# Gather order, last-batch buffers, constant products and ScalarE's queries by head in a language-model tower

## The edit

- GpSimd gathers the rows of batch 1 first, does that batch's bias and layer-norm factors, and gathers batches 2 and 3 behind that. The loads of the attention and expert weights wait for the rows of batch 1.
- The last batch has result buffers of its own: a new one for oS, and the tanh buffer for ogT. Its mean squares go to banks 0 and 1 and stand ahead of the output projection of batch 2; VectorE's `first_normalised` stands ahead of that batch's `add_outputs`. ScalarE does its last halves of weights at the end.
- The queries by head are made by ScalarE, as a copy with the mask column as scale, behind `values_out`; VectorE's version goes. In the head `layernorm(1)` stands ahead of the gates, and `scores(0, 0)` ahead of the transposes of batch 1.
- `keep_busy` puts products of two constants, whose result nobody reads, at points where TensorE waits: 12 at the end of linear attention, 14 before the last router, 6, 3, 4 and 9 in routing, and 9 before the first expert tile.

```diff
+def keep_busy(eng, s, bank, n):
+    for _ in range(n):
+        eng.matmul(s.psum[:, bank, 0:P], s.const("ident"), s.const("upto"), start=True, stop=True)
...
-    th = ar.take(T), ar.take(T)
+    th = ar.take(KC, T)
+    last_oS = more.take(KC, T)
+    oS_of = lambda b: last_oS if b + 1 == B else oS
+    ogT_of = lambda b: th if b + 1 == B else ogT
-    SP, MSQ, Y, Y_LAST = 6, (7, 6), (7, 6), (4, 5)
+    SP, Y, Y_LAST = 6, (7, 6), (4, 5)
+    msq_bank = lambda b, k: k if b + 1 == B else 7 - k
...
         deviations(0)
-        s.gather_tokens(eng, range(TT, NT))
+        s.gather_tokens(eng, range(TT, 2 * TT))
         add_bias(1)
         deviations(1)
+        s.gather_tokens(eng, range(2 * TT, NT))
         carried_queries(0)
...
     @block.sync
     def _(eng):
+        eng.wait_ge(s.rows_in[1], 16 * TT)
         s.load_attention_weights(eng)
...
+        def queries_by_head(b):                                    # ScalarE
+            eng.wait_ge(sem["qd"], b + 1)
+            for j in range(HPG):
+                m = eng.activation(qx[:, b % 2, j, :, :], qd, ACT.Copy, scale=c("headmask")[:, j:j + 1])
+                m.then_inc(sem["qx"], 1)
...
         def results_out(b):
             eng.wait_ge(sem["oT"], b + 1)
-            if b:
+            if 0 < b < B - 1:
                 eng.wait_ge(sem["og"], b * KC)
...
         def squares(b):
-            if b:
+            if b + 1 == B:
+                eng.wait_ge(sem["sg"], B * KC)
+            elif b:
                 eng.wait_ge(sem["yp"], b * 2)
...
         exponentials(0)
         values_out(0, 1)
+        queries_by_head(0)
         tanh(0, 0)
...
             if pre:
                 values_out(p + 1, 0)
                 values_out(p + 1, 1)
+                queries_by_head(p + 1)
             high_half(4 * p + 1)
-            high_half(4 * p + 2)
+            if pre:
+                high_half(4 * p + 2)
             results_out(p)
-            high_half(4 * p + 3)
             if pre:
+                high_half(4 * p + 3)
                 tanh(p + 1, 0)
                 tanh(p + 1, 1)
             squares(p)
...
         one_over_rms(B - 1)
+        high_half(X * KC - 2)
+        high_half(X * KC - 1)
...
         def scores(b, t):                                          # TensorE
             if t == 0:
-                eng.wait_ge(sem["qx"], b + 1)
+                eng.wait_ge(sem["qx"], (b + 1) * HPG)
+                eng.wait_ge(sem["kst"], b + 1)
...
         gates(0, 1)
+        scores(0, 0)
         transposes(1, 1)
         transposes(1, 0)
-        scores(0, 0)
         keys_up(0)
...
             carried(p, 3)
+            if not pre:
+                mean_squares(p, 0)
+                mean_squares(p, 1)
             if post:
                 outputs(p - 1, 0)
                 outputs(p - 1, 1)
...
-        for k in range(KC):
-            mean_squares(B - 1, k)
+        keep_busy(eng, s, 2, 12)
         outputs(B - 1, 0)
...
         def queries_and_keys(b):                                   # VectorE
             if b:
                 eng.wait_ge(sem["qi"], b)
+                eng.wait_ge(sem["qx"], b * HPG)
...
-        def queries_by_head(b):
-            eng.wait_ge(sem["qd"], b + 1)
-            for j in range(HPG):
-                m = eng.tensor_scalar(qx[:, b % 2, j, :, :], qd, c("headmask")[:, j:j + 1], None, ALU.mult)
...
         queries_and_keys(0)
-        queries_by_head(0)
+        layernorm(1)
         gate(0, 0)
         gate(0, 1)
-        layernorm(1)
...
             if post:
                 normalise(p - 1)
-            if pre:
-                queries_by_head(p + 1)
+            if not pre:
+                first_normalised()
             if post:
                 add_outputs(p - 1, 0)
...
         last_output_projection(1)                                  # softmax attention
+        keep_busy(eng, s, S_BANK, 14)
         n2_up(B - 1, 0, LAST_OUT)
...
                            start=n % NT == 0, stop=n % NT == NT - 1)
+            if n % 8 == 7:                                         # routing
+                keep_busy(eng, s, 7, (6, 3, 4, 0)[n // 8])
         m.then_inc(sem["src"], 1)
+        keep_busy(eng, s, 7, 9)
...
             if first:                                              # experts
+                keep_busy(eng, s, 7, 9)
                 load(0, 1)
```

More of the change, by code:

```diff
@@ L334, in tanh @@
                 eng.wait_ge(sem["sg"], (b - 1) * KC + k + 1)
-            eng.activation(th[k], ps[:, bank(f"g{k}", b), :], ACT.Tanh, scale=0.5).then_inc(sem["th"], 1)
+            eng.activation(th[:, k, :], ps[:, bank(f"g{k}", b), :], ACT.Tanh, scale=0.5).then_inc(sem["th"], 1)
         def keys_out(b):
@@ L355, in results_out @@
             eng.wait_ge(sem["oT"], b + 1)
-            if b:
+            if 0 < b < B - 1:
                 eng.wait_ge(sem["og"], b * KC)
             for k in range(KC):
-                eng.activation(oS[:, k, :], oT(k), ACT.Copy).then_inc(sem["oS"], 1)
+                eng.activation(oS_of(b)[:, k, :], oT(k), ACT.Copy).then_inc(sem["oS"], 1)
         def squares(b):
-            if b:
+            if b + 1 == B:
+                eng.wait_ge(sem["sg"], B * KC)
+            elif b:
                 eng.wait_ge(sem["yp"], b * 2)
@@ L365, in squares @@
                 eng.wait_ge(sem["oS"], b * KC + k + 1)
-                eng.activation(ogT[:, k, :], oS[:, k, :], ACT.Square).then_inc(sem["sq"], 1)
+                eng.activation(ogT_of(b)[:, k, :], oS_of(b)[:, k, :], ACT.Square).then_inc(sem["sq"], 1)
         def log_squares(b):
@@ L371, in log_squares @@
                 eng.wait_ge(sem["msp"], b * KC + k + 1)
-                eng.activation(ogT[:, k, :], ps[:, MSQ[k], :], ACT.Ln, bias=c("eps")).then_inc(sem["ln"], 1)
+                eng.activation(ogT_of(b)[:, k, :], ps[:, msq_bank(b, k), :], ACT.Ln, bias=c("eps")).then_inc(sem["ln"], 1)
         def one_over_rms(b):
@@ L376, in one_over_rms @@
                 eng.wait_ge(sem["ln"], b * KC + k + 1)
-                eng.activation(ogT[:, k, :], ogT[:, k, :], ACT.Exp, scale=-0.5).then_inc(sem["rinv"], 1)
+                eng.activation(ogT_of(b)[:, k, :], ogT_of(b)[:, k, :], ACT.Exp, scale=-0.5).then_inc(sem["rinv"], 1)
         gate_weights()
@@ L558, in mean_squares @@
             eng.wait_ge(sem["sq"], b * KC + k + 1)
-            if b + 1 == B:
-                eng.wait_ge(sem["h"], (b - 1) * 2 + k + 1)
-            elif k == 1:
+            if b + 1 < B and k == 1:
                 eng.wait_ge(sem["st"], (b + 2) * (TT - 1))
@@ L564, in mean_squares @@
                 eng.wait_ge(sem["zb"], b + 3)
-            else:
+            elif b + 2 == B:
                 eng.wait_ge(sem["sg"], B * KC)
-            eng.matmul(ps[:, MSQ[k], :], c("headmean"), ogT[:, k, :], start=True, stop=True).then_inc(sem["msp"], 1)
+            eng.matmul(ps[:, msq_bank(b, k), :], c("headmean"), ogT_of(b)[:, k, :], start=True, stop=True).then_inc(sem["msp"], 1)
         def outputs(b, half):
@@ L577, in outputs @@
                 for k in range(KC):
-                    m = eng.matmul(ps[:, at, (t % 2) * D:(t % 2 + 1) * D], ogT[:, k, t * P:(t + 1) * P],
+                    m = eng.matmul(ps[:, at, (t % 2) * D:(t % 2 + 1) * D], ogT_of(b)[:, k, t * P:(t + 1) * P],
                                    s.gwo[:, k, :], start=k == 0, stop=k == KC - 1)
@@ L716, in queries_and_keys @@
             o.after(eng.tensor_tensor(dec[:, b % 2, :].unsqueeze(2), ei[:, :, SUB - 1:SUB], ei[:, :, P - 1:P], ALU.mult))
-        def queries_by_head(b):
-            eng.wait_ge(sem["qd"], b + 1)
-            for j in range(HPG):
-                m = eng.tensor_scalar(qx[:, b % 2, j, :, :], qd, c("headmask")[:, j:j + 1], None, ALU.mult)
[L722 to L726, removed]
         def gate(b, k):
             eng.wait_ge(sem["th"], b * KC + k + 1)
-            eng.scalar_tensor_tensor(sg[:, b % 2, k, :], th[k], 1.0, ps[:, bank(f"g{k}", b), :], ALU.add, ALU.mult)\
+            eng.scalar_tensor_tensor(sg[:, b % 2, k, :], th[:, k, :], 1.0, ps[:, bank(f"g{k}", b), :], ALU.add, ALU.mult)\
                .then_inc(sem["sg"], 1)
@@ L753, in normalise @@
         def normalise(b):
+            og = ogT_of(b)
             for k in range(KC):
@@ L756, in normalise @@
                 eng.wait_ge(sem["oS"], b * KC + k + 1)
-                o.after(eng.scalar_tensor_tensor(ogT[:, k, :], oS[:, k, :], s.gnw_half, ogT[:, k, :],
+                o.after(eng.scalar_tensor_tensor(og[:, k, :], oS_of(b)[:, k, :], s.gnw_half, og[:, k, :],
                                                  ALU.mult, ALU.mult))
                 eng.wait_ge(sem["sg"], b * KC + k + 1)
-                eng.tensor_tensor(ogT[:, k, :], ogT[:, k, :], sg[:, b % 2, k, :], ALU.mult).then_inc(sem["og"], 1)
+                eng.tensor_tensor(og[:, k, :], og[:, k, :], sg[:, b % 2, k, :], ALU.mult).then_inc(sem["og"], 1)
         def add_outputs(b, i):
@@ L829, in _ @@
                 gate(p + 1, 1)
-            else:
```

(1 more changed line is left out.)

## The program it belongs to

```python
h = take(weight.T, x, axis=0) + bias                       # x: 4 x 512 token ids
# linear attention on layernorm(h): 16 heads, 8 key and 16 value columns each
q, k, v = x @ Wq, x @ Wk, x @ Wv
gk = log_sigmoid(x @ Wgk1 @ Wgk2 + bgk2) / 16
state = state * exp(gk) + k (outer) v ;  o = (q * 8**-0.5) . state     # token by token
g = x @ Wg
o = o * rsqrt(mean(o * o, head) + 1e-5) * gnw * (g * sigmoid(g))
h = h + o @ Wo
# softmax attention and experts on layernorm(h), each behind an RMS norm
a = n + attention(rmsnorm(n, g1))                          # 16 heads of 16, causal, rotary
y = a + sum over the top 2 of 8 experts of w * ((silu(r @ wg) * (r @ wu)) @ wd),  r = rmsnorm(a, g2)
h = h + y
```

## Baseline

| what | value |
|---|---|
| median of 3 runs | 805.83 us (805.03 to 806.21) |
| profiled execution, its own time | 805.98 us |
| its span | 804.2 us |
| mean granted TensorE clock | 0.915 |
| TensorE matmul busy | 629.3 us, 78% |
| VectorE / ScalarE / GpSimd busy | 457.0 / 349.5 / 376.7 us |

### Profiler output for the unedited kernel

One profiled execution on the slowest core, in us unless ns is written; L12 is line 12 of the kernel. 1 busy time (PEld: TensorE's weight loads), 2 busy tenths in 40 slices (PEclk: granted clock), 3 DMA queues, 4 the chain that ended last, 5 costly groups with the idle time before them and its releaser, 6 DMA issues. The chain is left out here.

```text
span 804.2 us, 15844 instructions
## 1 busy us (share of the span) xinstructions
PE 629.3 (78%) x5565; PEld 419.1 (52%) x5566; DVE 457.0 (57%) x855; ACT 349.5 (43%) x650; POOL 376.7 (47%) x420
## 2 busy tenths in 40 slices
PE   0859799986648778878878775008999999999995
PEld 0435465654324444545445434005777777777774
DVE  2377698873685576577384423873444444444442
ACT  1424557544326556546555552643333333333331
POOL 2722432230580863936639200473555555555552
PEclk9979899997868998999998987558999999999999
DMA  7900000000220020030011022630222222222222
GB/s 191 363 1 1 1 2 2 1 1 1 72 72 3 2 74 2 2 106 28 2 27 55 28 72 74 150 93 22 46 46 39 39 39 42 44 45 39 39 39 27
DMA packets 32610, 38.81 MB, mean 48 GB/s; under 512 B 8256, under 2 KB 26448, under 8 KB 32560
## 3 DMA queue, kind: packets, MB, share of 16 engines
q1 hardware_dynamic: 23056, 25.78, 10.4%
q0 software_dynamic: 9504, 12.35, 8.7%
HBM read 28.59 MB, written 9.45 MB: 47 GB/s over the span
## 5 line engine op out<-in xcount | busy, mean ns | idle before, releaser
L1824 PE MATMUL psum<-w_gate_up,scratch 128*128 x936 | 147.9, 315 | 1.1 <-DVE scratch L1874 1.0
L1426 DVE TENSOR_REDUCE scratch<-psum 128x2 f16<-128x768 f32 (+3 forms) x88 | 93.8, 1126 | 42.8 <-PE psum L1177 42.6
L1824 PEld LDWEIGHTS psum<-w_gate_up,scratch 128*128 128x128 f16 x936 | 91.2, 98 | 48.9 <-issue 3.0
L1039 ACT ACTIVATE scratch<-psum 128x1024 f32<-128x1024 f32 (+1 forms) x96 | 85.1, 886 | 37.4 <-PE psum L1204 36.6
L1802 PE MATMUL psum<-scratch 128*128 x663 | 78.9, 273 | 2.2 <-DVE scratch L1902 2.2
L1755 POOL DMA_INDIRECT scratch<-weights,pick x39 | 37.0, 950 | 86.9 <-DVE scratch L1884 86.3
L1893 DVE SCALAR_TENSOR_TENSOR scratch<-psum,scratch 128x352 f32<-128x352 f32 x78 | 40.9, 525 | 64.3 <-ACT scratch L1857 64.3
L1857 ACT ACTIVATE scratch<-psum 128x352 f32<-128x352 f32 x78 | 36.1, 463 | 91.1 <-PE psum L1824 91.1
L236 POOL TENSOR_TENSOR w_gate_up<-w_gate_up 128x704 f16<-128x704 f32 x16 | 26.0, 1623 | 99.0 <-ACT w_gate_up L351 99.0
L1779 POOL DMA_INDIRECT out_y<-scratch,target x39 | 63.2, 1621 | 17.9 <-issue 11.3
L1802 PEld LDWEIGHTS psum<-scratch 128*128 128x128 f16 x663 | 64.8, 98 | 9.7 <-issue 2.5
(11 more groups left out here) (227 smaller groups left out, 1246.9 us busy)
## 6 DMA issues: line engine op xcount, KB each, us to landing
w_gate_up<-in_wg SPq DMA_DIRECT2D x16, 352.0 KB, 9.3
w_gate_up<-in_wu SPq DMA_DIRECT2D x16, 352.0 KB, 4.4
n<-in_wd SPq DMA_DIRECT2D x40, 128.0 KB, 2.3
tokens<-n SPq DMA_DIRECT2D x4, 512.0 KB, 3.8
out_y<-h SPq DMA_DIRECT2D x4, 512.0 KB, 4.8
n<-in_wd SPq DMA_DIRECT2D x16, 64.0 KB, 2.3
scratch<-tokens,source POOLq DMA_INDIRECT x39, 2.8
scratch<-weights,pick POOLq DMA_INDIRECT x39, 2.3
```

The lines of the kernel that those rows point to most:

```text
L1039: eng.activation(pT[:, g // 2 % 2, 2 * i:2 * i + 2, 0:w], ps[:, slot:slot + 2, 0:w], ACT.Exp)\
L1426: eng.tensor_reduce(mxn[:, :, a0:a0 + n, t], of_heads, AX.X, ALU.max, negate=True).then_inc(sem["mx"], 1)
L1824: m = eng.matmul(ps[:, 2 * u + which, 0:HH], xT[:, r, a, k, :], w[:, bass.ds(e * KC + k, 1), b, u * HH:(u + 1) * HH] .rearrange("p a n -> ...
```

## Forecast, written ahead of the run

In linear attention TensorE bounds the middle, one batch's chain of small steps the head and tail. Minus 8, plus 4.5, minus 7.5, minus 3.3, minus about 1 (head's clock) gave minus 15: 790.5 us, range 782 to 799.

## Timing with the edit

Faster: a run takes 0.89% less time than it did.

| | before | after |
|---|---|---|
| median | 806.02 us (803.56 to 807.34, 6 runs) | 798.25 us (795.74 to 801.23, 6 runs) |
| ratio to before | | 0.9911, 95% interval 0.9885 to 0.9938 |
| profiled execution, its own time | 805.98 us | 798.34 us |
| its span | 804.2 us | 796.4 us |
| mean granted TensorE clock | 0.915 | 0.925 |

What follows compares the result with a forecast made beforehand.

Steps and rivals of the forecast that it cites:

- Head: Start of linear attention: first scores near 43 us instead of 51.18, minus 8 us, and about 1 more for the clock.
- Middle: Linear attention's rounds: ScalarE's added copies delay the gate, 2.4 us in the first round, about 2 later: plus 4.5 us.
- VectorE's freed time: Linear attention's rounds: the time VectorE gains by not making the queries by head is mostly slack.
- Tail: End of linear attention: copy near 177.5, last projection near 188, minus 6 us; twelve constant products about 1.5 more: minus 7.5.
- Later stages: Constant products bring 2 us at the first expert tile, 1.3 before the last router: minus 3.3; expert tiles' 254 us stay.
- The clock as a sum of places: Clock gains charged in linear attention: about 1 us at the head, about 1.5 at the tail's twelve constant products.
- The way to slower: Linear attention: gates delayed over 2.4 us in three rounds, clock falls, late gathers hold carried queries: 810 us; slower 0.03.

## Review

### Why the forecast gain was twice the measured one

The measured change is 7.8 us; the forecast was 15, and the time, 798.25 us, lies at the very edge of the range. The main cause of the gain is the gather order: with four gathers ahead of batch 1's bias, and not twelve, batch 1's rows are ready for TensorE when it has finished batch 0's projections. With the old order put back (and the weight loads not waiting) the kernel took 806.21 us against 806.02 before: the rest of the change together brings nothing, and two parts of it are known: the constant products are worth 5.9 us (804.15 without them) and the queries by head on ScalarE cost 7.0 (791.22 with VectorE making them in the rounds). What the last batch's own buffers bring was not measured by a kernel without them. By the traces the forecast missed most behind linear attention, 4.3 us: above all, softmax attention, which it put at nothing, ran 3.4 us longer at a lower clock. It missed 2.9 us in the tail, where GpSimd stretched a VectorE step and the clock fell, and 2.0 in the middle; the head gave 1.6 more than forecast.

- **Head, forecast minus 9 with the clock, measured minus 10.6: right, but for a part that was not in it.** The first scores came 10.6 us earlier, and TensorE kept the full clock over its short wait (16 score products 1.15 us instead of 2.09). The kernel before had a collision there that the forecast did not name: GpSimd's bias of batch 2 ran over a small VectorE product on the way to the queries by head (2.30 us, now 0.16). With the gathers of batches 2 and 3 put later, that bias no longer meets it. What carries is batch 1's normalised rows, at 39.93 us; with the old order and ScalarE's queries alone the first scores still came at 44.05 us, these rows at 45.83, and the time was 806.21 us.
- **Middle, forecast plus 4.5: measured plus 6.5.** The copies on ScalarE cost about what was said, where it was said: TensorE's wait for the gate grew from 4.76 to 7.17 us in the first round, and another 1.6 us went in the later ones. Missed was that GpSimd's bias of batch 2, 2.34 us long, now runs over VectorE's state update on TensorE's path, which took 1.81 us and not 0.48; TensorE waited 2.97 us, where it had waited 1.64, and the clock fell. The addition reads SBUF, and so does the update, twice. The Trainium skill, SBUF — State Buffer, section Who interferes with whom, says that a VectorE instruction with two SBUF inputs contends with a GpSimd instruction that reads SBUF. The trace agrees: 1.81 us beside the addition, 0.48 with it cut to 8 columns. Taking the collision away gave 1.3 us in the round and nothing in the time (798.54 us).
- **VectorE's freed time, forecast as mostly slack: right, and it makes this part of the change a loss.** With VectorE making the queries by head in the rounds the kernel took 791.22 us (four runs), 7.0 below the changed kernel; the last masked scores came 4.4 us earlier. The trace doesn't show the rest of the 7.0.
- **Tail, forecast minus 7.5: failed in its second half, measured minus 4.6.** The copy-out, forecast at 177.5 us, came at 173.16 against 180.01 before: 2.7 us of gain beyond the 4.15 of lead, near the 2.5 of the forecast. From there to the last projection the forecast had 10.5 us, and it took 11.9: one VectorE step took 2.01 us and not 0.74, beside a GpSimd low half of 1.84 us that the change itself had moved there. And the twelve constant products, which were to give 1.5 us, did not hold the clock: they ended at 182.93, the last projection started at 185.07 and took 5.41 us, as long as the slower projections of the kernel before (5.18 and 5.41). With ScalarE's last weight halves held back until the last results were gated, the projection started 0.88 us behind the constant products and took 3.72 us; but GpSimd's last low half then ended the stage, softmax attention started no earlier, and the kernel took 801.24 us, no gain. The 4.6 us are uncertain themselves: against a second trace of the kernel before they are 3.1, and in traces of three other variants the tail took 2.9 to 3.6 us longer than in the changed kernel's, with the clock already low at the mean squares (2.95 to 3.66 us instead of 1.98) and a second VectorE step stretched.
- **Later stages, forecast minus 3.3: the step that failed most, measured plus 1.0.** The constant products do their part: minus 1.5 at the last router, minus 2.1 at the first expert tile, though the nine ahead of the first transposes are still running when the tokens arrive and cost about 1.1 of it. Left out altogether they raise the time to 804.15 us, of which the trace explains 3 to 4 us. What the forecast left out is softmax attention, 283.9 us in two traces of the kernel before and 287.25 in the changed one (284.5 to 287.1 in its five variants), with two further stretches at the low clock, 2.0 and 2.3 us. They are not the constant products' doing, as both are there without them. The later one is in all six traces of changed kernels and in neither of the kernel before; the earlier one is in three of six. Why is open.
- **The clock as a sum of places.** The forecast charged the clock only where the change stands. TensorE: Matmul & The Clock Gate, a page of the Trainium skill, says in its section The HAM clock gate that the gate's activity window runs freely and is not reset by the kernel, so that the point of transition varies from run to run. The traces agree that it varies: in two traces of the kernel before, batch 2's output projection took 5.41 us at a mean granted clock of 0.69 and 3.72 at 1.00. Yet the stretches in softmax attention came alike in both. With the last halves held back one kernel took 795.39 to 804.56 us, with mean clocks from 0.932 down to 0.915.
- **The way to slower** (the queue delays the gates, the clock falls, late gathers hold up the carried queries, 810 us) had a true first part. The carried queries, at 48.26 us and 6 us later than before, held nothing up that the trace shows.

### What to carry to other kernels

Before moving work from a busy engine to a free one, follow the order of the free engine's queue: here four copies ahead of a result copy cost TensorE 2.4 us at the first round's end, while VectorE, the engine that was "busy", was idle for 8.6 us while they ran. When a lead moves a chain, look at what it lands beside: twice here a GpSimd instruction fell on VectorE's step just ahead of TensorE, for 1.3 us each, and in the tail the clock took 1.7 us more; once, in the head, the new order took such a pair apart, and the VectorE step was 2.1 us shorter. And hold a lead of a few microseconds in one stage as won only when the next stages' own lengths, taken from the traces, have stayed the same. A second trace of the same kernel tells how large a lead has to be: here two of them differed by 1.9 us at one point.

### What the runs showed of the hardware

- At the end of linear attention the constant products held the clock only in the one trace in which the real work followed soon: when TensorE waited 2.14 us behind them (or 3.33, with VectorE making the queries by head) the last projection's 16 products took 5.41 us (mean granted clock 0.69), when it waited 0.88 us 3.72 (1.00).
- The same products behind the same waits (1.12 and 0.55 us) got different clocks in two kernels that differ nowhere near them: 1.07 and 1.94 us for a row of eight 128x512 products, 2.3 us in all until the next head transposition. Two traces of one kernel agreed there to 0.01 us (15.49 and 15.48), and differed by 1.7 us in another projection.
- A VectorE step with two SBUF inputs took 0.74 us alone and 2.01 beside a GpSimd subtraction; a product of two SBUF tiles took 0.69 us alone and 1.95 beside one, with VectorE making the queries by head. Each such step ended a fixed time behind the end of the GpSimd instruction, 0.55 us with 512 columns, 0.28 with 256 and 0.02 with 4. So the cost is what is left of the GpSimd instruction: 0.76 us for the state update with VectorE making the queries by head (1.24 against 0.48), 1.33 in the changed kernel (1.81), 1.81 without constant products (2.29), and 2.14 for the small product in the kernel before (2.30 against 0.16).
